# A Mamba-style block with a fixed point on one core: softplus polynomial in factors, and the order of work where one chunk ends and the next begins

## What was changed

The bracket of the polynomial is written as its leading coefficient times one real factor and four quadratic ones. ScalarE squares exp(-|a|) plus a shift for each quadratic factor; VectorE multiplies the factors up, in five passes and a last one with the leading coefficient and relu. At the boundary all four spreads of delta (`drep`) are made by VectorE, and so are the last y (`y_last`) and the copy of C (`crep_out`), which ScalarE made. x times D (`xd_in`) of the first slot is taken from PSUM before the polynomial's end. The mixed product (`x_mixed`) is made in two halves, with its copies and the copies of y between them. The copy of h to a second tile is replaced by two tiles used in turn. The transposes of the output and the residual of a chunk move into the first slot of the next one.

```diff
@@ -54,14 +54,18 @@
-S_STATS, S_NORM, S_UPDATE, S_SILU = 4, 5, 7, 11
-def log1p_coefficients(degree):
+def log1p_factors(degree):
...
     fit = np.polynomial.chebyshev.Chebyshev.fit(at, np.log1p(at) / at, degree, domain=[0, 1])
-    return [float(x) for x in fit.convert(kind=np.polynomial.polynomial.Polynomial).coef]
+    poly = fit.convert(kind=np.polynomial.polynomial.Polynomial)
+    roots = poly.roots()
+    real = [float(r.real) for r in roots if abs(r.imag) < 1e-9]
+    pairs = [(float(-r.real), float(r.imag ** 2)) for r in roots if r.imag > 1e-9]
+    assert len(real) == 1 and len(pairs) == 4
+    return float(poly.coef[-1]), real[0], pairs
@@ -220,6 +224,8 @@
         dabs, dexp_, drelu, dpoly = (uflat[:, 1024 * k:1024 * (k + 1)] for k in range(4))
+        dsq = (dabs,) + tuple(uflat[:, 1024 * k:1024 * (k + 1)] for k in range(4, 7))
+        lead, real_root, factors = log1p_factors(9)
         N_FIRST, N_SECOND, NW, N_X = 5, 5, 6, 2 + NB * (NC - 1) + 5
@@ -474,14 +480,20 @@
-            def c_tiles(vu, b):
+            def c_square(vu):
...
+            def c_norm(vu):
...
+            def c_spread(vu, b):
@@ -489,6 +501,12 @@
+            def c_tiles(vu, b):
+                c_square(vu)
+                c_norm(vu)
+                c_spread(vu, b)
@@ -611,16 +629,19 @@
-            def xm_out(c):
-                act.wait_ge(xm_mm, c + 1)
-                for k in range(2):
-                    A(xm[:, 2 * k:2 * k + 2, :], ups[:, 2 * k:2 * k + 2, 0:XW], ACT.Copy).then_inc(xm_sb, 1)
+            def squares(c, *ks):
+                act.wait_ge(dt_exp, c + 1)
+                if c and 1 in ks:
+                    act.wait_ge(u_ok, c * UC * 16)
+                for k in ks:
+                    A(dsq[k], dexp_, ACT.Square, bias=factors[k][0]).then_inc(dt_sq, 1)
+            def xm_out(c, k):
+                act.wait_ge(xm_mm, c * 2 + k + 1)
+                A(xm[:, 2 * k:2 * k + 2, :], ups[:, 2 * k:2 * k + 2, 0:XW], ACT.Copy).then_inc(xm_sb, 1)
             def decay_start(c):
-                act.wait_ge(delta_ok, c + 1)
-                for k in range(2, 4):
-                    A(drep(k), delta[:, k, :].rearrange("p (k o d) -> p k o d", k=8, o=1).to_broadcast([128, 8, 4, 32]),
-                      ACT.Copy).then_inc(drep_a, 1)
                 for n in range(8):
@@ -651,17 +672,29 @@
                 slot(w + 1, 1, EV - 1, last=True, nxt=False, ahead=ahead if more else None)
+                if more:
+                    squares(c + 1, 0)
                 head(1, EV - 1)
-                for blk in range(2):
-                    act.wait_ge(summed, (w + 1) * 8 + 7 + blk)
-                    A(yTs[:, blk, :], yps[:, blk, 0:T], ACT.Copy).then_inc(y_ev, 1)
-                if more:
-                    xm_out(c + 1)
+                if more:
+                    squares(c + 1, 1)
+                act.wait_ge(summed, (w + 1) * 8 + 7)
+                A(yTs[:, 0, :], yps[:, 0, 0:T], ACT.Copy).then_inc(y_ev, 1)
+                if more:
+                    xm_out(c + 1, 0)
+                act.wait_ge(summed, (w + 1) * 8 + 8)
+                A(yTs[:, 1, :], yps[:, 1, 0:T], ACT.Copy).then_inc(y_ev, 1)
+                if more:
+                    squares(c + 1, 2, 3)
+                    xm_out(c + 1, 1)
                 root(w + 1)
+                if more:
+                    c_square((c + 1) * UC)
                 normalise(w + 1)
-                y_final(w + 1, 1)
-                if more:
-                    c_tiles((c + 1) * UC, 0)
+                if more:
+                    c_norm((c + 1) * UC)
+                    c_spread((c + 1) * UC, 0)
+                act.wait_ge(gy_ok, (w + 1) * 2 + 2)
+                tail(1, EV - 1)
                 for m in range(2):
@@ -670,7 +703,6 @@
                 if more:
-                    c_out((c + 1) * UC, 0)
                     decay_start(c + 1)
@@ -678,9 +710,10 @@
             A(Aneg[:, :], Aneg[:, :], ACT.Exp).then_inc(a_exp, 1)
-            xm_out(0)
+            squares(0, 0, 1, 2, 3)
+            xm_out(0, 0)
+            xm_out(0, 1)
             c_tiles(0, 0)
-            c_out(0, 0)
             act.wait_ge(a_neg, 1)
@@ -811,11 +850,11 @@
-            def norms_0(c):
+            def norms_copy(c):
...
                 V.tensor_copy(bcs[:, :, :, :].rearrange("p t k n -> p t (k n)"), xm[:, 0:NT, DI:XW]).then_inc(m_step, 1)
-                bc_sum(c * UC)
+                xd_in(ups[:, 0:NT, 0:DI], 0)
@@ -863,6 +896,19 @@
+            def y_last(w):
+                dve.wait_ge(n_T, w + 1)
+                for blk in range(2):
+                    V.tensor_scalar(yT[:, 1, blk, 1:T + 1], mm[:, 1, blk * T:(blk + 1) * T], chan[:, blk, 0:1],
+                                    chan[:, blk, 1:2], ALU.mult, ALU.add).then_inc(gy_ok, 1)
+            def crep_out(vu, b):
+                dve.wait_ge(crep_mm, vu + 1)
+                for k in range(2):
+                    V.tensor_copy(crep[:, b, 2 * k:2 * k + 2, :].rearrange("p q t -> p (q t)"), mm[:, k, :]).then_inc(crep_ok, 1)
@@ -926,34 +970,30 @@
                 for b in range(NB):
-                    V.tensor_scalar(hTn[:, b * T:(b + 1) * T], mm[:, 1, b * T:(b + 1) * T], modT[:, 1, b:b + 1],
+                    V.tensor_scalar((hT, hTn)[c % 2][:, b * T:(b + 1) * T], mm[:, 1, b * T:(b + 1) * T], modT[:, 1, b:b + 1],
                                     modT[:, 0, b:b + 1], ALU.mult, ALU.add).then_inc(h_T, 1)
-            def keep_h(c):
-                dve.wait_ge(h_T, c * 2 + 2)
-                V.tensor_scalar(hT[:, :], hTn[:, :], 1.0, None, ALU.mult).then_inc(h_kept, 1)
-            def softplus(c, k0, k1):
-                for k in range(k0, k1):
+            def softplus(c, *ks):
+                for k in ks:
                     if k == 0:
                         dve.wait_ge(dt_exp, c + 1)
-                        V.tensor_scalar(dpoly, dexp_, coef[-1], None, ALU.mult).then_inc(poly, 1)
+                        V.scalar_tensor_tensor(dpoly, dexp_, -real_root, dexp_, ALU.add, ALU.mult).then_inc(poly, 1)
                         continue
-                    dve.wait_ge(poly, c * 10 + k)
-                    if k < 10:
-                        V.scalar_tensor_tensor(dpoly, dpoly, coef[9 - k], dexp_, ALU.add, ALU.mult).then_inc(poly, 1)
+                    dve.wait_ge(poly, c * 5 + k)
+                    if k < 5:
+                        dve.wait_ge(dt_sq, c * 4 + k)
+                        V.scalar_tensor_tensor(dpoly, dsq[k - 1], factors[k - 1][1], dpoly, ALU.add, ALU.mult).then_inc(poly, 1)
                     else:
                         dve.wait_ge(dt_relu, c + 1)
-                        V.tensor_tensor(delta[:, :, :].rearrange("p k d -> p (k d)"), dpoly, drelu,
-                                        ALU.add).then_inc(delta_ok, 1)
+                        V.scalar_tensor_tensor(delta[:, :, :].rearrange("p k d -> p (k d)"), dpoly, lead, drelu,
+                                               ALU.mult, ALU.add).then_inc(delta_ok, 1)
...
                 dve.wait_ge(delta_ok, c + 1)
-                for k in range(2):
+                for k in range(4):
                     V.tensor_copy(
@@ -966,7 +1006,6 @@
                 last.then_inc(quarter_d, 1)
-                xd_in(xm[:, 0:NT, 0:DI], 0)
@@ -995,7 +1034,7 @@
                 scans(c * UC, 0, 0, True, first=c * 16,
-                      after=mixed(c * UC + 1, 1, c * (UC - 1) + 1))
+                      after=([(1, lambda: residual(c - 1, True))] if c else []) + mixed(c * UC + 1, 1, c * (UC - 1) + 1))
                 with dve.Fori(0, EV - 1) as i:
@@ -1010,43 +1049,41 @@
                 if more:
-                    softplus(c + 1, 0, S_STATS)
+                    softplus(c + 1, 0, 1, 2)
                 stats(w + 1)
...
                 if more:
-                    softplus(c + 1, S_STATS, S_NORM)
+                    norms_copy(c + 1)
+                    softplus(c + 1, 3)
                 normalise(w + 1)
...
                 if more:
-                    norms_0(c + 1)
-                    softplus(c + 1, S_NORM, S_UPDATE)
+                    bc_sum((c + 1) * UC)
+                    softplus(c + 1, 4, 5)
                     inverse((c + 1) * UC)
-                if more:
-                    softplus(c + 1, S_UPDATE, S_SILU)
+                y_last(w + 1)
                 if more:
...
+                    first_inputs(c + 1)
+                    crep_out((c + 1) * UC, 0)
                 dve.wait_ge(z_silu, c * 2 + 2)
...
                                 yT[:, :, :, 1:T + 1].rearrange("p b k t -> p k b t"), ALU.mult).then_inc(s_ok, 1)
-                if more:
-                    keep_h(c + 1)
-                    first_inputs(c + 1)
                 if not more:
...
                                     None, ALU.mult).then_inc(o_sc, 1)
-                residual(c, True)
+                if not more:
+                    residual(c, True)
...
             ln1_mod(0)
-            keep_h(0)
@@ -1056,15 +1093,17 @@
```

(68 more changed lines are left out.)

## The computation

```python
# x: (2, 1024, 128); sa, ca, ga, sb, cb, gb come from c @ wmod
h = layernorm(x) * (1 + ca) + sa
x = x + ga * attn(h)
h = layernorm(x) * (1 + cb) + sb
x = x + gb * ffn(h)          # 12 experts, 2 taken per token, and one shared

def attn(h):                 # D_INNER 256, D_STATE 16, DT_RANK 8
    x, z = split(h @ W_in.T)
    dt_low, B0, C0 = split(x @ W_x.T)
    delta = softplus(dt_low @ W_dt.T + b_dt)
    A = -exp(A_log)
    def fp_step(y_prev):
        x_tilde = (x - y_prev) @ W_mix.T + y_prev
        bc = shift1(y_prev) @ W_bc.T
        B, C = normalize(B0 + bc[:16]), normalize(C0 + bc[16:])
        # over t: h = exp(delta*A)*h + (delta*x_tilde)*B ;  y = h.C + D*x_tilde
        return layer_norm(selective_scan(x_tilde, delta, A, B, C, D))
    y = 0
    repeat 8 times: y = y + 0.99 * (fp_step(y) - y)
    y = fp_step(y)
    return silu(z + shift1(y) @ W_zy.T) * y @ W_out.T
```

## Where the time went without the edit

| | before |
|---|---|
| time, median of 3 runs | 2170.97 us (2169.15 to 2172.26) |
| profiled execution's own time | 2170.93 us |
| its span | 2169.0 us |
| granted TensorE clock, mean | 0.968 |
| VectorE busy | 1949.6 us (90%) |
| TensorE busy | 1669.6 us (77%) |
| GpSimd busy | 1593.1 us (73%) |
| ScalarE busy | 1581.6 us (73%) |

### Profiler output for the unedited kernel

The page is one execution under the profiler, slowest core; times in us unless marked ns, Lnnn a source line. Parts: engine busy times, 40 slices in busy tenths (PEclk is TensorE's granted clock), DMA queues, the critical chain, the costliest instruction groups (busy, mean ns, idle before and its releaser), DMA issues.

```text
span 2169.0 us, 46361 instructions
## 1 busy us (share of the span) xinstructions
PE 1669.6 (77%) x13626; PEld 1168.6 (54%) x13626; DVE 1949.6 (90%) x3701; ACT 1581.6 (73%) x4190; POOL 1593.1 (73%) x1293
## 2 busy tenths in 40 slices
PE   3877787777877877777878777777777778767985
PEld 2655555554555555554555555555555555545774
DVE  3899999998899999998999999998999999996465
ACT  3887777876877778777877877877878778763354
POOL 0788888874788788874778788875788888782574
PEclk7999999998999999998999999999999999997998
DMA  5000000000000000000000000000000000004013
GB/s 50 1 1 0 0 0 0 0 0 1 1 0 0 0 0 0 0 0 1 2 0 0 0 0 0 0 0 0 2 0 0 0 0 0 0 11 154 24 51 91
DMA packets 58450, 21.25 MB, mean 10 GB/s; under 512 B 38934, under 2 KB 54956, under 8 KB 58380
## 3 DMA queue, kind: packets, MB, share of 16 engines
q1 hardware_dynamic: 55628, 14.74, 3.1%
q0 software_dynamic: 2752, 5.64, 1.0%
HBM read 15.46 MB, written 4.92 MB: 9 GB/s over the span
## 4 chain that ended last, share of the span: by engine, by line
PE 32%; DVE 20%; issue 18%; POOL 14%; ACT 11%; DVEq 2%; SPq 2%; DMA 1%; POOLq 0%; ACTq 0%
PE ups L1318 12%; DVE hring L896 12%; POOL gring L384 10%; PE yps L1297 6%; PE mm L1261 5%; ACT U L471 5%; ACT nrm L533 3%; PE mm L1256 2%; PE mm L1330 2%; DVE U L947 2%; SPq L301 2%; DVEq L896 2%; DVE xD L832 1%; POOL y_rows L432 1%; ACT nmr L530 1%
## 5 line engine op out<-in xcount | busy, mean ns | idle before, releaser
L384 POOL TENSOR_TENSOR gring<-hring,crep 128x1024 f32<-128x1024 f32 x576 | 1362.4, 2365 | 353.2 <-DVE hring L896 289.3
L896 DVE TENSOR_TENSOR_SCAN hring<-decay,hcar,ups 128x256 f32<-128x256 f32 x2304 | 1531.0, 725 | 38.7 <-PE ups L1318 29.4
L471 ACT ACTIVATE U<-v,Bn 128x256 f32<-128x256 f32 x2176 | 895.9, 498 | 0.0
L1318 PE MATMUL ups<-ident,U 128*128 128x128 f32 x4608 | 642.5, 280 | 11.4 <-ACT U L471 7.3
L1318 PEld LDWEIGHTS ups<-ident,U 128*128 128x128 f32 x4608 | 506.1, 142 | 211.4 <-issue 179.4
L1297 PE MATMUL yps<-gring,sel 128*32 128x256 f32 x4608 | 372.4, 393 | 253.4 <-POOL gring L384 253.4
L1297 PEld LDWEIGHTS yps<-gring,sel 128*32 128x32 f32 x4608 | 91.6, 108 | 390.1 <-POOL gring L384 336.3
L487 ACT ACTIVATE Bn<-bcs,rn 128x16 f32<-128x16 f32 x144 | 36.4, 300 | 139.2 <-DVE rn L823 139.2
L1261 PE MATMUL mm<-imix,yT 128*128 128x256 f32 x544 | 134.2, 389 | 0.0
L1277 PE MATMUL mm<-ident,cexp 128*128 128x128 f32 x576 | 79.8, 283 | 57.8 <-DVE xD L832 33.6
L196 POOL TENSOR_TENSOR U<-v,Bn 128x1024 f32<-128x1024 f32 x16 | 39.4, 2491 | 114.8 <-DVE v L828 114.8
(11 more groups left out here) (235 smaller groups left out, 1986.6 us busy)
## 6 DMA issues: line engine op xcount, KB each, us to landing
decay<-in_We SPq DMA_DIRECT2D x12, 384.0 KB, 6.9
decay<-in_We SPq DMA_DIRECT2D x12, 192.0 KB, 6.7
gring<-y_rows SPq DMA_DIRECT2D x8, 256.0 KB, 4.9
xmid<-in_hidden SPq DMA_DIRECT2D x8, 128.0 KB, 3.3
h_rows<-U SPq DMA_DIRECT2D x4, 256.0 KB, 2.3
out<-xmid SPq DMA_DIRECT2D x8, 128.0 KB, 1.9
U<-h_rows,nx POOLq DMA_INDIRECT x43, 2.6
y_rows<-U,nx POOLq DMA_INDIRECT x43, 2.3
```

Source lines behind the costliest of these rows:

```text
L384: nc.gpsimd.tensor_tensor(gring[:, g % 4, :, :], hring[:, g % 4, :, :], crep[:, b, q:q + 1, :].to_broadcast([128, 4, T]), ALU.mult).then_i ...
L471: last = A(U[:, q, tt, :, 32 * n:32 * n + 32], v[:, b, tt, :].rearrange("p (k d) -> p k d", k=8), ACT.Copy, scale=Bn[:, b, tt, 4 * q + n:4 ...
L896: last = V.tensor_tensor_scan(hring[:, g % 4, j, :], decay[:, tile, b, :], ups[:, (2 * g + k) % 4, (j % 2) * T:(j % 2 + 1) * T], car(tile, ...
L1318: last = TR(ups[:, (2 * g + k) % 4, (j % 2) * T + 128 * tt:(j % 2) * T + 128 * tt + 128], U[:, q, tt, 4 * blk + j, :], ident[:, :])
```

## Measured

| | before | after |
|---|---|---|
| time, median | 2170.76 us (2169.15 to 2172.26, 4 runs) | 2152.26 us (2149.08 to 2153.64, 4 runs) |
| span of the profiled execution | 2169.0 us | 2150.0 us |

The account below looks back on a forecast made before the run. The prediction took VectorE to bound the stretch at the three chunk boundaries and the prologue. It summed 4.3 us a boundary, 13 for three, and 2.5 in the prologue: 2171 less 15.5, so 2156 us, range 2149 to 2165.

Parts of the forecast that it names:

- The passes go, and v comes 8 us earlier: Chunk boundary: five of VectorE's eleven 1.23 us passes before delta go; v near 527.7 instead of 535.6.
- The normalisation stayed where it was: Chunk boundary: normalisation left near 520.8, since ScalarE has squares ahead of the root.
- The mixed product in two halves: Chunk boundary: halving it lets the last sum and its copy come about 1.2 us earlier.
- Part is given back, 4.3 us a boundary remain: After v: first scans near 539.5, not 544.17, bank 6 decays near 540.8, not 544.87; 13 us for three boundaries.
- The loss: Between v and first scan: U 4.06 us, copies of C 1.3, gate 1.2 to 2.5, output projection 2.9 as before.
- The prologue gives 2.5 us: Prologue, run once: the shorter polynomial less two spreads of delta gives 2.5 us.
- The rival: Boundary: squares delay y's copies and root, VectorE's copies wait for GpSimd; 10 us more each, near 2177; slower: 0.03.
- The deferral of output and residual: Boundary: residual and output transposes move into the first slot, where VectorE waits for decays; no separate size given.

## Afterwards

### Why the prediction was right

The forecast was 2156 us (2149 to 2165) and the time was 2152.26. The main cause of the gain is the five passes of 1024 elements that VectorE no longer makes before delta. With the old polynomial put back into the new order the kernel took 2169.99 us, ratio 1.0003 to the kernel before: none of the gain was left. The order is what lets them count: with the new polynomial alone in the old order the kernel took 2162.31 us, 7.7 of the 18.5 us. There VectorE waited 3.57 us for ScalarE's small squares of B and C and 2.95 us for its silu before it came to v (delta times x, which releases GpSimd in the new chunk). Neither part alone gives the sum, 7.7 and nothing against 18.5. Each part was run in one placing only: with the old polynomial in the new order six of its passes stood ahead of the last y, for which TensorE waited 5.00 us, and another placing of them was not run.

In what follows, times within a boundary are counted from the start of ScalarE's exponential for the polynomial; the gate is silu(z) times y, and the fifth product is the fifth of GpSimd's products with C in the new chunk, behind which the shift against the kernel before stays the same.

- "The passes go, and v comes 8 us earlier." Held. v began 23.50 us after the exponential before and 15.37 after. With the old polynomial in the new order it began at 21.02, so 5.65 us of the 8.1 are the passes and 2.5 us the order. The normalisation stayed where it was, as said: the reciprocal came 9.3 us after the exponential's start in both. The mixed product in two halves was only to make up for the squares in ScalarE's queue. With the product whole again v came 0.55 us later and the kernel took 2155.51 us, an interval that overlaps the kernel after.
- "Part is given back, 4.3 us a boundary remain." Held in size at the first and third boundary, where the fifth product came 4.5 us earlier. (The forecast's own rows give 4.7 us at the scan and 4.1 at the decays; 4.3 stands between.) The loss was put to U, the copy of C and the gate between v and the output projection, and to a projection of 2.9 us as before. Both are there, but two things were not in it. First, VectorE's operations with two SBUF inputs and GpSimd's four products waited for each other in turn: from the start of U to the end of the gate took 6.9 us, where the rows alone (1.22 us for each U, 1.28 for the copy, 1.23 for the gate) would give 5.0, an estimate. The copy from PSUM costs nothing there: with it on ScalarE again the gate took 2.91 us instead of 1.71 and the time was the same (2153.56 us). The order counts: with the gate ahead of U, gate, U and copy took 9.7 us instead of 7.1, and the kernel was 7 us slower (2159.25 us). Second, TensorE stood idle for 3.67 us until the copy of C was made, and the projection took 3.65 us, not 2.9, at the lower clock; with the old polynomial in the new order it took 1.98.
- "The prologue gives 2.5 us." This is the term that was mis-sized; the forecast gives no working for it, and its own prices, five passes of 1.23 less two spreads of 0.69 and half a microsecond for the first pass, make 4.3. v in the prologue came 4.4 us earlier (53.55 to 49.17). What went on into the loop was 3.4 us (the fifth product came at 80.34 before and 76.90 after), for there ScalarE's decays are what the scans wait for, 1.91 us before and 1.78 after, and these began 3.4 us earlier (55.78 and 52.34).
- Not in the sum at all: TensorE's clock. The second boundary gained 5.6 us and not 4.5, because the same four matmuls of the projection took 2.58 us there and 3.65 at the first. Stretches of a microsecond in the trace after, of the first and of the second boundary (length, TensorE's busy time, then its granted clock as a share of full speed):

```profile
533.00:534.00 1.00, 1.00 (x2) 0.50 0.00 0
535.00:536.00 1.00, 1.00 (x12) 1.00 0.00 0
1010.00:1011.00 1.00, 1.00 (x8) 1.00 0.00 0
```

TensorE stood idle for 3.7 us ahead of both and was then at 1.2 GHz; at the second boundary it was back at 2.4 GHz during the projection, at the first only behind it:

```profile
530.60 3.65 PE L1553 MATMUL yps<-hring,wout 128*128 128x512 f32 x4
...
1007.97 2.58 PE L1553 MATMUL yps<-hring,wout 128*128 128x512 f32 x4
```

At the end of the first chunk, too, TensorE left the lower clock sooner: the same eight matmuls of a sum of y took 1.08 us before (at 493.92) and 0.64 after (at 490.50). There the shift grew from 3.4 to 4.0 us, and at the end of the third chunk by another 0.4. So the 19.0 us between the spans are 3.4 in the prologue, 4.5, 5.6 and 4.5 at the boundaries, and 1.0 at the ends of chunks. The last, and 1.1 us of the second boundary, were no part of the forecast; without them the gain would be 16.9 us, against the 15.5 forecast.

The rival, that squares and VectorE's new copies eat the gain, is answered by rows: two of the squares (1.06 us each) lay in time that ScalarE spent waiting for the last sum of y, 3.98 us before, and with the two behind the last copy of y the table load for the root came 0.8 us later (7.69 us after the exponential against 6.89), but VectorE's reciprocal did not; and the copies from PSUM did not wait for GpSimd.

The deferral of output and residual was not settled in the times: with both back ahead of the first slot the kernel took 2153.14 us, the same within the intervals. By the traces it is worth about 0.9 us a boundary, where the projection took the same time (fifth product at 46.32 without it and 45.45 with it).

### What to carry to other kernels

Count a shortened chain on one engine only as far as its queue then runs on: with the polynomial alone, 7.7 us of a possible 18.5 came through, since two waits for ScalarE stood between the start of the polynomial and the operation that releases GpSimd. Where VectorE works beside a busy GpSimd, add up its whole stretch, and place operations from PSUM there, which cost the same beside it (0.67 and 0.68 us); the order of those with two SBUF inputs counts, 7.1 or 9.7 us for the same three operations, and it is worth starting one just ahead of GpSimd's row. A moved wait also changes which clock TensorE has for what comes behind it, which was 1.1 us for one projection.

### What the runs showed of the hardware that was not expected

- VectorE's multiplication of 1024 elements with both inputs in SBUF took 1.23 us alone, 1.71, 2.73 and 2.91 us beside GpSimd's products, and two of U took 4.06 or 5.74 us, by where in GpSimd's sequence they began. GpSimd's own products of U's tiles took 1.89 us at the end of the row with no such operation of VectorE's beside it and 2.87 us with one. The starts and ends show them taking turns: an operation begun while the other engine's ran ended 1.1 us (VectorE) or 1.75 us (GpSimd) behind it. The copies from PSUM beside them stayed at 0.64 us a piece.
- The same projection in the same kernel ran in 3.65 us at one boundary and 2.58 at the next, behind the same idle time of 3.7 us. So a difference of a microsecond at one boundary is no verdict on a schedule.
- A switch of ScalarE's table cost no more than the load itself: silu ended at 523.86, the load took from 523.88 to 525.16, and the first decay began at 525.17. The Trainium skill, page "ScalarE: Activation LUTs", section "What ACT_TABLE_LOAD costs", gives about 1283 ns for the load, which this trace agrees with, and about 1380 ns of drain on top, 2.66 us in all. Here no such drain is seen between the neighbours, and the measurement decides.
